# A two-branch graph layer on one core: the last chunk's second branch kept whole for eight units, its right half copied to another bank

**Trace summary.** One profiled execution on the slowest core, in us unless ns is written; L12 is line 12 of the kernel. 1 busy time (PEld: TensorE's weight loads), 2 busy tenths in 40 slices (PEclk: granted clock), 3 DMA queues, 4 the chain that ended last, 5 costly groups with the idle time before them and its releaser, 6 DMA issues.

```text
span 407.5 us, 5463 instructions
## 1 busy us (share of the span) xinstructions
PE 402.4 (99%) x1925; PEld 337.1 (83%) x1925; DVE 229.2 (56%) x322; ACT 198.2 (49%) x264; POOL 20.0 (5%) x27
## 2 busy tenths in 40 slices
PE   8999999999999999999999999999999999999996
PEld 4888888888888888888888888888888888899895
DVE  4987574852748335582556805558066570756433
ACT  5876375522674145740466405762066720846044
POOL 0002000010000100010000200002000020000100
PEclk9999999999999999999999999999999999999999
DMA  7999865770757607494174832658235781540100
GB/s 261 416 404 415 342 207 163 262 246 0 221 192 259 204 2 263 147 299 164 53 254 150 290 129 80 229 180 293 93 125 185 226 295 46 177 133 2 51 2 26
DMA packets 23388, 76.26 MB, mean 187 GB/s; under 512 B 2961, under 2 KB 3729, under 8 KB 23377
## 3 DMA queue, kind: packets, MB, share of 16 engines
q1 hardware_dynamic: 21888, 71.97, 51.2%
q0 software_dynamic: 1200, 3.93, 2.7%
q10 hardware_dynamic: 288, 0.20, 0.2%
HBM read 73.99 MB, written 2.10 MB: 187 GB/s over the span
## 4 chain that ended last, share of the span: by engine, by line
PE 98%; DVE 1%; ACT 0%; issue 0%; ACTq 0%
PE agg L579 26%; PE agg L578 25%; PE agg L577 25%; PE merged L658 3%; PE agg L612 3%; PE agg L617 3%; PE agg L622 3%; PE layer L646 2%; PE layer L647 2%; PE layer L649 2%; PE agg L699 1%; PE agg L594 0%; PE layer L677 0%; PE agg L598 0%; PE agg L603 0%; PE merged L666 0%
## 5 line engine op out<-in xcount | busy, mean ns | idle before, releaser
L577 PE MATMUL agg<-adj_hi,x_hi 128*128 128x512 f32 (+1 forms) x488 | 183.6, 376 | 0.0
L579 PE MATMUL agg<-adj_hi,x_lo 128*128 128x512 f32 (+1 forms) x488 | 183.1, 375 | 0.0
L578 PE MATMUL agg<-adj_lo,x_hi 128*128 128x512 f32 (+1 forms) x488 | 183.1, 375 | 0.0
L418 DVE TENSOR_TENSOR adj_lo<-adj_raw,adj_hi 128x1024 fp32r<-128x1024 f32 (+1 forms) x128 | 150.8, 1224 | 34.6 <-ACT adj_hi L272 33.4
L272 ACT ACTIVATE adj_hi<-adj_raw 128x1024 fp32r<-128x1024 f32 (+1 forms) x128 | 127.1, 1051 | 20.0 <-PE agg L579 12.3
L578 PEld LDWEIGHTS agg<-adj_lo,x_hi 128*128 128x128 f32 x488 | 91.9, 188 | 16.7
L577 PEld LDWEIGHTS agg<-adj_hi,x_hi 128*128 128x128 f32 x488 | 91.9, 188 | 16.6
L579 PEld LDWEIGHTS agg<-adj_hi,x_lo 128*128 128x128 f32 x488 | 91.8, 188 | 16.5
L425 DVE TENSOR_TENSOR h_lo<-agg,h_hi 128x512 fp32r<-128x512 f32 (+1 forms) x16 | 10.8, 675 | 85.0 <-ACT h_hi L299 85.0
L299 ACT ACTIVATE h_hi<-agg 128x512 fp32r<-128x512 f32 (+1 forms) x16 | 9.4, 585 | 96.5 <-PE agg L579 96.5
L432 DVE TENSOR_TENSOR h_lo<-h,h_hi 128x512 fp32r<-128x512 f32 (+1 forms) x31 | 21.2, 684 | 37.0 <-ACT h L306 37.0
(11 more groups left out here) (83 smaller groups left out, 189.6 us busy)
## 6 DMA issues: line engine op xcount, KB each, us to landing
adj_raw<-adj_tiles SPq DMA_DIRECT2D x126, 512.0 KB, 4.5
x_raw<-x_units SPq DMA_DIRECT2D x15, 256.0 KB, 6.3
resid<-x POOLq DMA_DIRECT2D x8, 256.0 KB, 4.0
out<-normed POOLq DMA_DIRECT2D x7, 256.0 KB, 2.4
adj_raw<-adj_tiles SPq DMA_DIRECT2D x4, 256.0 KB, 4.4
w_raw<-w_in_out SPq DMA_DIRECT2D x1, 512.0 KB, 5.9
x_raw<-x_units ACTq DMA_DIRECT2D x1, 128.0 KB, 3.4
x_raw<-x_units SPq DMA_DIRECT2D x1, 128.0 KB, 3.1
```

The costliest lines, as they stand in the source:

```text
L418: nc.vector.tensor_tensor(adj_lo[:, u % RING, start:], adj_raw[:, u % RING, start:], adj_hi[:, u % RING, start:].bitcast(F32), ALU.subtrac ...
L577: nc.tensor.matmul(agg[s][:, at], xh, ah, start=kt == 0, stop=False)
L578: nc.tensor.matmul(agg[s][:, at], xh, al, start=False, stop=False)
L579: mm = nc.tensor.matmul(agg[s][:, at], xl, ah, start=False, stop=kt == KT - 1)
```

**Starting point.**

- time, median of 3 runs: 408.89 us (408.73 to 408.99)
- the profiled execution's own time: 409.03 us
- its span in the trace: 407.5 us
- PE (TensorE matmul) busy: 402.4 us, 99% of the span, 1925 matmuls
- PEld (weight load) busy: 337.1 us, 83%
- DVE (VectorE) busy: 229.2 us, 56%
- ACT (ScalarE) busy: 198.2 us, 49%
- chain that ended last: PE 98%, DVE 1%, ACT 0%
- granted TensorE clock: 1.0

**Reference program.**

```python
def _cxin_conv(x, a, eps, W, b):
    ax = a @ x
    h = ax + (1.0 + eps[0]) * ax
    for i in range(3):
        h = relu(h @ W[i].T + b[i])
    return h

out1 = _cxin_conv(x, adj, eps1, W1, b1)
out2 = _cxin_conv(x2, adj, eps2, W2, b2)
merged = concatenate((out1, out2), axis=1) @ Wm.T + bm
out = layernorm(x + merged)          # over the 128 columns, eps 1e-5
```

**Change tried.** Branch 1 of the last chunk is aggregated in 512 columns for the first four groups (8 units); ScalarE then copies the right 256 columns from `agg[BR1]` to `agg[BR1_RIGHT]`, and the last 8 units go on in halves as before. The kernel's third adjacency unit is loaded and rounded by k tile, as the second is. Layers inside the chunk order wait once, for the low part, in place of waiting for the high part and then the low one. The last three stores count on one semaphore. The short warm-up matmuls write to another bank.

```diff
+    BY_K = 3
...
-                if first(c) and u < 2:
+                if first(c) and u < BY_K:
                     sp.dma_start(adj_raw[:, u, C:], adj_tiles[0, u, :, 1:, :].rearrange("p k i -> p (k i)")
...
             for u in range(UNITS):
                 load_x(u)
-                if u == 1:
-                    load_k0(1)
+                if 0 < u < BY_K:
+                    load_k0(u)
                 load_unit(0, u)
...
-            for part in stored_last:
-                sp.wait_ge(part, 16)
+            sp.wait_ge(stored_last, 3 * 16)
...
                         split_x(u)
-                        if u == 1:
-                            split_k0(1, WHOLE)
+                        if 0 < u < BY_K:
+                            split_k0(u, WHOLE)
...
             chunk(LAST)
 
             br0, left, right = halves(LAST)
+            act.wait_ge(group_done, CHUNKS * GROUPS - AHEAD)
+            nc.scalar.activation(agg[BR1_RIGHT][:, RIGHT], agg[BR1][:, RIGHT], ACT.Copy).then_inc(right_moved, 1)
             split_agg(LAST, *br0)
...
-            def multiply(s, at, units):
+            def multiply(s, at, units, moved_after=False):
...
+                        stop = kt == KT - 1 or (moved_after and kt == units[-1] * KU + KU - 1)
...
-                    pe.wait_ge(*((adj_k0_hi[1], 1) if u == 1 and k == 0 else (adj_hi_ready, u + 1)))
+                    pe.wait_ge(*((adj_k0_hi[u], 1) if u < BY_K and k == 0 else (adj_hi_ready, u + 1)))
...
             def group(c, g):
 
                 pe.wait_ge(adj_lo_ready, c * UNITS + (g + 1) * GU)
-                for s, at in halves(c):
-                    if g == 0 and not first(c) and s != BR1_RIGHT:
+                for s, at in halves(None):
+                    if g == 0 and not first(c):
 
                         pe.wait_ge(h_lo_ready[s], c * SPLITS - (SPLITS - 1))
-                    mm = multiply(s, at, range(g * GU, (g + 1) * GU))
+                    moved_after = isinstance(c, int) and c == LAST and g == GROUPS - AHEAD - 1 and s == BR1
+                    mm = multiply(s, at, range(g * GU, (g + 1) * GU), moved_after)
...
-                if l == 0 or bank is not layer_bank(c, s, l - 1):
+                in_loop = not (isinstance(c, int) and c == LAST)
+                if in_loop:
+
+                    pe.wait_ge(h_lo_ready[s], count(s, c, SPLITS, l + 1))
+                elif l == 0 or bank is not layer_bank(c, s, l - 1):
                     pe.wait_ge(h_hi_ready[s], count(s, c, SPLITS, l + 1))
...
-                pe.wait_ge(h_lo_ready[s], count(s, c, SPLITS, l + 1))
+                if not in_loop:
+                    pe.wait_ge(h_lo_ready[s], count(s, c, SPLITS, l + 1))
...
             for _ in range(WARM_UP_SHORT):
-                nc.tensor.matmul(agg[BR1_RIGHT][:, 0:P], warm[:, 0:P], warm[:, 0:P], start=True, stop=True)
+                nc.tensor.matmul(layer[BR0][:, 0:P], warm[:, 0:P], warm[:, 0:P], start=True, stop=True)
...
             mm.then_inc(agg0_done, 1)
+            pe.wait_ge(right_moved, 1)
             multiply(*left, tail[:4])
```

More of the change, by code:

```diff
@@ L108, in gnn_resnorm_kernel @@
         adj_loaded = sems("adj_loaded", RING)
-        adj_k0_loaded = sems("adj_k0_loaded", 2)
-        adj_k0_hi = sems("adj_k0_hi", 2)
+        adj_k0_loaded = sems("adj_k0_loaded", BY_K)
+        adj_k0_hi = sems("adj_k0_hi", BY_K)
         adj_first_hi_right = sem("adj_first_hi_right")
@@ L136, in gnn_resnorm_kernel @@
         low_seeded = sem("low_seeded")
+        right_moved = sem("right_moved")
         right_ready = sem("right_ready")
@@ L158, in gnn_resnorm_kernel @@
         stored = sem("stored")
-        stored_last = sems("stored_last", 3)
+        stored_last = sem("stored_last")
         def first(c):
@@ L227, in _ @@
             sp.wait_ge(normed_ready, LAST * Q + Q // 2)
-            sp.dma_start(out_rows[LAST][:, 0:Q // 2, :], normed[:, 0:Q // 2, :]).then_inc(stored_last[0], 16)
+            sp.dma_start(out_rows[LAST][:, 0:Q // 2, :], normed[:, 0:Q // 2, :]).then_inc(stored_last, 16)
             sp.wait_ge(normed_ready, LAST * Q + Q // 2 + 1)
-            sp.dma_start(out_rows[LAST][:, Q // 2:Q - 1, :], normed[:, Q // 2:Q - 1, :]).then_inc(stored_last[1], 16)
-            for part in stored_last:
-                sp.wait_ge(part, 16)
+            sp.dma_start(out_rows[LAST][:, Q // 2:Q - 1, :], normed[:, Q // 2:Q - 1, :]).then_inc(stored_last, 16)
+            sp.wait_ge(stored_last, 3 * 16)
         @block.gpsimd
@@ L269, in split_unit @@
             def split_unit(c, u):
-                start = C if first(c) and u < 2 else 0
+                start = C if first(c) and u < BY_K else 0
                 act.wait_ge(adj_loaded[u % RING], c * (16 * UNITS // RING) + 16 * (u // RING + 1))
@@ L382, in _ @@
             act.wait_ge(last_normed, 1)
-            act.dma_start(out_rows[LAST][:, Q - 1:, :], normed[:, Q - 1:, :]).then_inc(stored_last[2], 16)
+            act.dma_start(out_rows[LAST][:, Q - 1:, :], normed[:, Q - 1:, :]).then_inc(stored_last, 16)
         @block.vector
@@ L576, in multiply @@
                         kt, xh, xl, ah, al = operands(branch[s], u, k, at)
-                        nc.tensor.matmul(agg[s][:, at], xh, ah, start=kt == 0, stop=False)
-                        nc.tensor.matmul(agg[s][:, at], xh, al, start=False, stop=False)
-                        mm = nc.tensor.matmul(agg[s][:, at], xl, ah, start=False, stop=kt == KT - 1)
+                        goes_on = at != WHOLE
+                        stop = kt == KT - 1 or (moved_after and kt == units[-1] * KU + KU - 1)
+                        nc.tensor.matmul(agg[s][:, at], xh, ah, start=kt == 0, stop=False, skip_group_check=goes_on)
+                        nc.tensor.matmul(agg[s][:, at], xh, al, start=False, stop=False, skip_group_check=goes_on)
+                        mm = nc.tensor.matmul(agg[s][:, at], xl, ah, start=False, stop=stop, skip_group_check=goes_on)
                 return mm
```

**Estimate beforehand.** The prediction took TensorE to bound the kernel from its first adjacency unit to the end of the aggregation. Its terms, 0.6 + 0.1 = 0.7 us, led from 408.89 to 408.2 us, range 407.8 to 408.7 us.

**Outcome.** Change in run time: -0.18%.

The changed kernel takes 408.42 us (median of 14 runs) against 409.01 us for the kernel before (14 runs); the ratio is 0.9982 with a 95% interval of 0.9975 to 0.9989, about 0.7 us less. The forecast was 408.2 us, in a range of 407.8 to 408.7, with "within 0.2%" as the likeliest case. The two medians themselves lie 0.59 us apart.

A forecast was written before the change was run, and what follows sets the result against it.

The forecast's parts named there:

- within 0.2%: Whole kernel: the case of a time within 0.2% of the kernel before, chance 0.62; faster 0.33, slower 0.05.
- TensorE bounds the kernel: First adjacency unit to end of aggregation: TensorE 99% busy, so only shorter PE work or a closed PE gap saves time.
- the sum: Whole kernel: 0.6 us from merged pairs plus 0.1 us from unit 2's gap, 0.7 us in all.
- A pair of halves costs 0.012 us more than one whole: Last chunk's first four groups, branch 1: each of 48 merged pairs saves 0.012 us, about 0.6 us together.
- already step at 0.23 us: Middle layers: matmuls already step at 0.23 us, so merging their waits removes nothing from the path.
- The copy is off the path: Last chunk, ScalarE: copying the right half costs under 0.7 us, and PE needs it only after 48 branch-0 matmuls, 10.9 us.
- the forecast's way to a slower kernel: Last chunk: copy late behind VectorE's statistics, PE stalls about 1.5 us before the left half, 409.7 us; chance of slower 0.05.
- The third unit by k tile: Kernel start: splitting unit 2 by k tile can close its opening gap, 1.00 us against 0.91, at most 0.1 us.
- The single waits and the single semaphore of the stores: Middle layers and last three stores: h_lo pieces are ready early and the last store decides, so neither saves anything.

The follow-up runs named there:

- the second trace: The changed kernel run again unaltered, beside the one with the third unit whole: 408.22 us (12 runs), ratio 0.9976 to the kernel before.

**Why the prediction was right, and which term was small.**

**What set the outcome.** The time fell by 0.18% (0.9982, interval 0.9975 to 0.9989), and the gain that the traces pin down comes from the first eight units of the last chunk, where branch 1 is 48 matmuls of 512 columns in place of 96 of 256. From unit 3's first matmul to the last merge inside a chunk the kernel before takes 358.29 us and the changed one 357.59. With that part alone the distance was 357.60 us; with all the rest of the change and this part undone it was 358.29 again. Doing the reverse in seven chunks, 624 pairs, cost 9.38 us. So the cause of the 0.70 us is shown from both sides and at scale. The whole times do not separate the parts: that part alone stood at 0.9986 and the rest alone at 0.9988.

**TensorE bounds the kernel, so only its own work counts.** Right for the stretch that was changed. The chain of waits is 97% PE after the change, and what the 48 fewer matmuls save reaches the kernel's last pass undiminished. The chains show that pass, before and after:

```profile
404.79 0.37 ACT normed L380
```

```profile
403.60 0.37 ACT normed L383
```

It begins 404.79 - 372.92 = 31.87 us behind the last merge inside a chunk before, and 403.60 - 371.75 = 31.85 us after. But the time also contains what lies outside the span, and a change in this the sum put at nothing: it was 1.49 to 1.65 us in all 46 executions of the kernel before that were taken beside the experiments, and in the changed kernel 1.8 us in the mean (26 executions, up to 2.70). So about 0.2 us of the saving is lost there, in the mean.

**A pair of halves costs 0.012 us more than one whole, 0.6 us in all.** The mechanism and this term were right: a run of 24 half steps took 358.96 - 356.09 = 2.87 us in the kernel before, twelve whole steps 2.72, so a group costs 0.15 us more and four groups 0.6. The saving between the two landmarks was 0.70 us, and the step that failed is another: the forecast held that the layer matmuls "already step at 0.23 us" and would give nothing. Six of them take 1.39 us behind a run of halves and 1.36 behind whole matmuls, with one wait or with two; two decimals of a single step hid this. Three of the four groups are followed by layers before the merge, which adds 3 x 0.03 = 0.1 us; behind the fourth stands the merge itself, with 1.79 us in place of 1.78. The sum of the rows is 4 x 0.15 + 3 x 0.03 = 0.7 us.

The Trainium skill, TensorE: Matmul & The Clock Gate, section "Wait — 56ns, not 53.3ns?", puts a fixed cost of about 2.5 ns on each warm matmul beside its columns divided by 2.4 GHz. The direction agrees, a fixed cost that a merged pair pays once, but not the size: by these runs 256 columns more take 0.2267 - 0.1200 = 0.1067 us, which is 256 columns at 2.4 GHz, and leave 0.1200 - 0.1067 = 0.0133 us fixed per matmul inside a run (0.1200 is (358.96 - 356.20) / 23, the run of halves without its first step, which takes 0.11). By that figure of the Trainium skill the change would be worth an estimated 0.1 us (48 x 2.5 ns); the measurement decides.

**The copy is off the path.** Right. It took 0.37 us at 378.01 us, behind a wait of 4.10 us for VectorE's statistics. That wait was the forecast's way to a slower kernel. It is real, but TensorE waits for the copy only before the left half, at 384.27 us, so 5.9 us of slack were left.

**The third unit by k tile is worth at most 0.1 us.** Right in size: its opening four matmuls fell from 1.00 us to 0.91, and rose to 1.06 when the part was undone. The difference in time, 408.57 against 408.22 us with ratios 0.9979 and 0.9976, is too small for its intervals. The forecast put nothing else at the start, and here more than this part may differ: beside the second trace the mean span was 407.87 us for the kernel before (23 executions) and 406.62 for the changed one (12), 1.2 us less with 0.24 either way, where the distance, the pass behind it and unit 2's gap account for 0.8. Which part of the change would bring the other 0.4 us, or whether those executions merely began faster, stays open.

**The single waits and the single semaphore of the stores bring nothing.** Right for the waits: the kernel with two waits and the one with one both cover the distance in 357.60 and 357.59 us. The store semaphore was never undone alone; the last store's issue to landing is 1.8 us in the rows of both kernels, and more is not shown.

**The sum.** The forecast was 0.6 + 0.1 = 0.7 us; the first series gave 0.7 us (0.45 to 1.0 by the interval) and a second one 1.0 us (0.6 to 1.4). That the first number is met so exactly is in part luck: the layers' 0.1 us was missing from the sum, the kernel's start may have given more than the 0.1 us, and about 0.2 us was lost outside the span. The measurement can't tell 0.7 from 0.8 us.

**What to carry to other kernels.**

In a stream that keeps TensorE full, count the instructions as well as the columns: here each matmul cost 0.0133 us beside its columns, so splitting an accumulation is to be put off until its halves are needed apart, and 0.37 us of copying on an idle engine buys that back. When a change is worth a fifth of a per cent, compare traces by the distance between two landmarks behind the start: it repeated within 0.01 us, where the times of the same kernel spread over more than 1 us. Then look at the start and at the time outside the span apart, because the distance leaves them out. Take the price of a kind of step from a whole run of it, and look at the steps behind the run too: here they gave about an eighth of the saving.

Where an accumulation is to go on in a bank that another engine filled, look at what last wrote there. The Trainium skill, PSUM — Partial Sum Buffer, section "PSUM: the matmul accumulator", says that ScalarE's writes leave the bank's written bits alone, that a starting matmul clears them for the whole bank, and that a later matmul overwrites where a bit is clear. By it, moving the short warm-up matmuls of 128 columns to another bank belongs to the copy: the bank of the right half is left with the bits of full-width warm-ups. No run here tried the copy without that move.

**What the runs showed of the hardware.**

**The first unit's pace differs between executions, and the clock record of the trace goes with it.** In the second trace of the changed kernel two pairs of the first matmuls took 1.19 and 0.85 us and the next 0.67 and 0.46; in the one with halves in every chunk the slow pace (1.19 and 0.85 us a pair, then four in 1.67) lasted to about 11 us and unit 3 began at 16.45 us, against 13.86 to 14.66 in the others. A pair at 0.85 us is 0.425 us a step, close to twice 0.2267. The profile lists the granted clock as 1.00 all the same, but the record in the traces has no entry for the first microseconds. Its first entry, at full clock (2.4 GHz), comes 7.5 us after the span's start in the second trace of the changed kernel, 10.8 us in the one with halves in every chunk and 6.25 us in the kernel before, where a slow pair ends at 6.22 us. In the other four traces it comes at 4.7 to 5.6 us, and no pair that begins after it takes over 0.70 us. TensorE had run the same warm-up in all of them, from 1.45 to about 4.9 us, and then stood for at most 0.2 us in the two with the longest slow pace. By the Trainium skill, TensorE: Matmul & The Clock Gate, section "Wait — 56ns, not 53.3ns?", 512 columns at 1.2 GHz step at 426.7 ns, and these rows agree. What makes the clock rise earlier or later was not tried. It moves the whole kernel. The first pairs of the kernel before and of the changed one:

```profile
5.03 1.19 PE agg L594 x2
```

```profile
5.22 0.70 PE agg L599 x2
```

The pair is 0.49 us shorter in the changed kernel and begins 0.19 us later, which makes 0.30 of the 0.36 us by which unit 1 began earlier.

**A run of 256-column matmuls slows the six or so 512-column ones behind it**, 1.38 to 1.39 us against 1.36, whether they are layers or aggregation. What in the engine does this stays open.

**Outside its span the changed kernel sometimes takes longer.** The time exceeded the span by 1.7 us or more in 12 of the changed kernel's 26 executions, in 6 of 12 with the third unit whole and in 2 of 12 with the merged pairs alone; in the 62 executions of the kernels that keep branch 1 in halves (the kernel before, all but the merged pairs, halves in every chunk) it never passed 1.65. Two of the seven traces are of such executions, the changed kernel's first (2.70 us) and the one with the third unit whole (2.08). Each has one packet of instructions (0.02 MB) behind the end of its span, in the stretches 408.4 to 408.6 us and 407.5 to 408.0 us:

```profile
q8 instruction: 1, 0.02, 29.0%
```

```profile
q8 instruction: 1, 0.02, 17.0%
```

The share is of 16 engines over the stretch, so the packets took 0.93 and 1.36 us. None of the other five traces has one there. So it looks as if an execution of the changed program at times ends on a fetch of code; this is read from two traces and not tested, and why it goes with the merged pairs stays open.
